# Three of sixteen token tiles through all experts instead of two, in bursts of one tile and four expert blocks

## The diff under test

Three tiles of a group go through all experts, so 13 of 16 are gathered in seven groups (52 cycles). A burst now takes one tile and four expert blocks (the same 512 columns), so a group has 96 bursts and 96 sets where it had 64 and 64. A cycle has four places for pieces where it had two; twenty of the 52 cycles use up to four, the others up to two or three. The ring has eight slots; the convolution weights (448 KB a layer), formerly resident, are written to DRAM at the start and streamed back a layer at a time. TensorE's spare matmuls (`keep_busy`) go, and the four scaled rows of a slot are summed in TensorE's accumulator, which shortens the end of a tile on VectorE.

```diff
-RING = 7
+RING = 8
...
-GTILES = 14
+GTILES = 13
...
-GROUP = 2 * P
-BURSTS = NKEY // 2
+DTILES = 3
+GROUP = DTILES * P
+
+BLOCKS = 4
+BURSTS = DTILES * NKEY // BLOCKS
...
+PLACES = ("first", "third", "fourth", "second")
...
+LIGHT = (0, 9, 10, 11, 12, 21, 22, 23, 24, 33, 34, 35, 36, 45, 46, 47, 48, 49, 50, 51)
+FULL = tuple(c for c in range(52) if c not in LIGHT)
...
+BODY = dict(sizes=(4, 3, 3, 3), dense=(1, 2, 3), copies=(12, 24, 36),
...
+            sets=spots(range(21, 25), "third", "fourth") + spots(range(25, 33), "second")
+            + spots(range(33, 37), "third", "fourth") + spots(range(37, 45), "second")
+            + spots(range(45, 49), "third", "fourth") + spots((49, 50), "third", "fourth", "second")
+            + spots((51,), "third", "second"),
+            free=spots(LIGHT, *PLACES) + spots(FULL, "first", "second") + spots(range(1, 6), "third"),
+            end=(51, "fourth"))
+TAIL = dict(sizes=(4, 4, 4, 4), last=True, end=(60, "first"),
+            free=spots(range(8), "first") + spots(range(8, 60), "first", "second"))
...
-        dw = sb("dw", [P, LAYERS * TAPS, DIM])
+        dw = sb("dw", [P, 2, TAPS, DIM])
...
+            def load_dw(m, k):
+
+                sp.wait_ge(centred, at(2, m * 2 * LNS + 2 * (k + 1)))
+                sp.dma_start(dw[:, (k + 1) % 2, :, :], dw_d[(k + 1) % LAYERS]).then_inc(dw_in[(k + 1) % 2], 16)
+
+            def load_burst(q, i):
+                a = BLOCKS * i % NKEY
+                u = BLOCKS * i // NKEY * (P // STAGED)
+                if i >= 2:
+                    sp.wait_ge(gated_d, at(4, (q - 1) * BURSTS + (i - 1)))
+                sp.dma_start(mask[:, i % 2, :, :, :],
+                             masks_d[at(0, q - 1), :, u:u + P // STAGED, a:a + BLOCKS, :])\
+                  .then_inc(mask_in[i % 2], 16)
                 if i >= 2:
                     sp.wait_ge(burst_made, at(3, (q - 1) * BURSTS + (i - 1)))
...
-            def keep_busy(spare, times):
-
-                for _ in range(times):
-                    mm(spare[:, 0:INTER], ident[:, :], w1[:, 0, :], start=True, stop=True)
...
                 pe.wait_ge(scaled, at(27, q * GSLOTS + (slot + 4)))
-                mm(bank_u[:, :].rearrange("p (k d) -> p k d", d=DIM), ident[:, :],
-                   ring[:, slot % RING, ON_DVE:TOPK, DIM:2 * DIM], start=(head == 0), stop=(head == PH - 1))\
-                    .then_inc(row_summed, 1)
+                for k in range(ON_DVE, TOPK):
+                    last = mm(bank_u[:, 0:DIM], ident[:, :], ring[:, slot % RING, k, DIM:2 * DIM],
+                              start=(head == 0 and k == ON_DVE), stop=(head == PH - 1 and k == TOPK - 1))
+                last.then_inc(row_summed, 1)
...
-                for a in range(2):
-                    last = mm(bank_d[:, a * GROUP:(a + 1) * GROUP], down[:, i % 2, a, :], dense_q[:, :],
+                d = BLOCKS * i // NKEY
+                for a in range(BLOCKS):
+                    last = mm(bank_d[:, a * P:(a + 1) * P], down[:, i % 2, a, :], dense_q[:, d * P:(d + 1) * P],
                               start=True, stop=True)
                 last.then_inc(crossed, 1)
...
-                v.tensor_reduce(summed_t[:, :], bank_u[:, :].rearrange("p (k d) -> p d k", d=DIM), AX.X, ALU.add)\
-                    .then_inc(sum_read, 1)
                 after(s)
+                v.tensor_tensor(summed[:, :], summed_d[:, :], bank_u[:, 0:DIM], ALU.add).then_inc(sum_read, 1)
...
+            def prior(q, plan, c, place):
+                kind, i = plan.piece.get((c, place), (None, 0))
+                if kind == "sets":
+                    hot_rows(q, i)
...
+            def gated(q, plan, c, place):
+                kind, i = plan.piece.get((c, place), (None, 0))
+                if kind == "burst":
+                    gate_burst(q, i)
+                if kind == "sets":
+                    hot_rows(q, i + 1)
...
+            def added_up(q, plan, c, place):
+                kind, i = plan.piece.get((c, place), (None, 0))
+                if kind == "burst":
+                    add_burst(q, i)
```

More of the change, by code:

```diff
@@ L77, in __init__ @@
         self.front = {starts[b] - TILES * CHUNKS + st: (b, st)
[L78 to L82, removed]
+                      for b in range(1, QUAD if last else QUAD + 1) for st in range(STAGES)}
+        self.copies, self.soft = dict(zip(copies, range(DTILES))), dict(zip(soft, range(DTILES)))
         self.lists, self.extra, place = {}, {}, 0
@@ L93, in __init__ @@
                 place += 1
-        self.first = {c: ("sets", 2 * i) for i, c in enumerate(scatter)}
-        self.second = {c: ("turn", i) for i, c in enumerate(turns)}
+        self.piece = {at_place: ("turn", i) for i, at_place in enumerate(turns)}
+        for i, at_place in enumerate(sets):
+            assert at_place not in self.piece
+            self.piece[at_place] = ("sets", 2 * i)
         if self.burst:
[L99 to L107, removed]
+            assert end not in self.piece
+            self.piece[end] = ("end", 0)
+            spots = [(c, p) for c in range(self.cycles) for p in PLACES if (c, p) in free and (c, p) not in self.piece]
+            assert len(spots) >= BURSTS, len(spots)
+            order = [(c, p) for c in range(self.cycles) for p in PLACES]
+            for i, at_place in enumerate(spots[:BURSTS]):
+                assert order.index(at_place) < order.index(end)
+                self.piece[at_place] = ("burst", i)
@@ L109, in __init__ @@
         self.held, holder = {}, None
         for c in range(self.cycles):
[L111 to L115, removed]
+            for p in PLACES:
+                kind, i = self.piece.get((c, p), (None, 0))
+                for piece in ((kind, i), (kind, i + 1) if kind == "sets" else (None, 0)):
+                    if piece[0]:
+                        self.held[piece] = holder
+                        holder = (piece[0], piece[1] + 1)
@@ L117, in soft_place, with seat, stored @@
+    def seat(self, g):
+        if g < 0 or g == GTILES - 1 and not self.last:
+            return 2
+        return 0 if g == len(self.tiles) else g % 2
+    def stored(self, g):
+        return 0 if self.seat(g) == 2 else g // 2
     def soft_place(self, c):
@@ L123, with spots @@
 PLACED = 50
[L125 to L134, removed]
+LIGHT = (0, 9, 10, 11, 12, 21, 22, 23, 24, 33, 34, 35, 36, 45, 46, 47, 48, 49, 50, 51)
+FULL = tuple(c for c in range(52) if c not in LIGHT)
+def spots(cycles, *places):
+    return tuple((c, p) for c in cycles for p in PLACES if p in places)
+HEAD = dict(sizes=(4, 3, 3, 3), dense=(1, 2, 3), copies=(12, 24, 36),
+            listing=(14, 15, 16, 18, 26, 27, 28, 30, 38, 39, 40, 42), soft=(20, 32, 44),
+            turns=((20, "second"), (32, "second"), (44, "second")),
+            sets=spots(range(21, 29), "first", "second") + spots(range(33, 41), "first", "second")
+            + spots(range(45, 49), "first", "third", "second") + spots((49, 50), "first", "second"))
+BODY = dict(sizes=(4, 3, 3, 3), dense=(1, 2, 3), copies=(12, 24, 36),
+            listing=(14, 15, 16, 18, 26, 27, 28, 30, 38, 39, 40, 42), soft=(20, 32, 44),
+            turns=((21, "first"), (33, "first"), (45, "first")),
+            sets=spots(range(21, 25), "third", "fourth") + spots(range(25, 33), "second")
[6 more added lines that the diff above has]
+            free=spots(range(8), "first") + spots(range(8, 60), "first", "second"))
 class Count:
@@ L324, in build @@
         sum_read = sem("sum_read")
-        out_ready, out_free = sem("out_ready"), [sem("out_free0"), sem("out_free1")]
+        out_ready, out_free = sem("out_ready"), [sem(f"out_free{i}") for i in range(3)]
         dve_done = sem("dve_done")
@@ L386, in load_next @@
[L386 to L390, removed]
+                sp.dma_start(up[:, i % 2, :, :], t["up_b"][:, a:a + BLOCKS, :]).then_inc(experts_in[i % 2], 16)
             def store_set(q, u):
-                sp.wait_ge(set_copied, at(5, q * (2 * SETS) + 4 * (u + 1)))
+                sp.wait_ge(set_copied, at(5, q * (DTILES * SETS) + 4 * (u + 1)))
@@ L397, in store_end @@
                 sp.wait_ge(end_copied, at(6, q))
-                for d in range(2):
+                for d in range(DTILES):
                     if plan.last:
@@ L410, in place_ends, with piece_moves @@
                           .then_inc(end_placed, 16)
+            def piece_moves(q, plan, c, place):
+                kind, i = plan.piece.get((c, place), (None, 0))
+                if kind == "burst" and i + 2 < BURSTS:
+                    load_burst(q, i + 2)
+                if kind == "sets" and i % 4 == 2:
+                    store_set(q, i // 4)
+                if kind == "end":
+                    store_end(q, plan)
             def moves(q, plan):
                 if plan.burst:
-                    sp.wait_ge(set_stored, at(7, q * (16 * GROUP // STAGED)))
+                    sp.wait_ge(set_stored, at(7, q * (16 * STORES)))
@@ L415, in moves @@
```

(155 more changed lines are left out.)

254 lines of the change are left out of this document (112 added, 142 removed).

## The program it belongs to

```
h = conv front(x)                                # embedding, 8 x (depthwise conv, norm, MLP, residual), norm
h = h + linear_attention(layernorm(h))
q = layernorm(h)                                 # 16384 tokens x 128
s, idx = top_k(sub_scores(q), 8)                 # per head: two lists of 128 keys, 8 of each kept
best_s, best_pos = top_k(all 64 sums, 8)         # per head: 8 experts; index = a*128 + b
w_down, w_up = w_down_embed[indices], w_up_embed[indices]     # 8 heads x 8 experts, rows of 128
vals = gelu(q . w_down) * softmax(best_s)
out = h + sum over the 64 of vals * w_up
```

## The kernel as it stood

| what | value |
|---|---|
| time, median of 3 | 9506.46 us (9502.39 to 9507.19) |
| profiled execution: own time, span | 9532.29 us, 9530.5 us |
| PE, PEld busy | 7921.6 us (83%), 5856.2 us (61%) |
| DVE busy | 7192.1 us (75%) |
| ACT busy | 5596.1 us (59%) |
| POOL busy | 7081.0 us (74%) |
| DMA: software queue (gathers), hardware queue | 956.77 MB, 35.3% of 16 engines; 373.03 MB, 13.8% |
| chain that ended last | POOL 60%, issue 20%, PE 11%, DVE 6% |

### Profiler output for the unedited kernel

One profiled execution on the slowest core, in us unless ns is written; L12 is line 12 of the kernel. 1 busy time (PEld: TensorE's weight loads), 2 busy tenths in 40 slices (PEclk: granted clock), 3 DMA queues, 4 the chain that ended last, 5 costly groups with the idle time before them and its releaser, 6 DMA issues.

```text
span 9530.5 us, 146092 instructions
## 1 busy us (share of the span) xinstructions
PE 7921.6 (83%) x32094; PEld 5856.2 (61%) x32094; DVE 7192.1 (75%) x38094; ACT 5596.1 (59%) x10084; POOL 7081.0 (74%) x7318
## 2 busy tenths in 40 slices
PE   8878788888888888888888888888888888688863
PEld 6666565666656566665666656566665666456631
DVE  2677878787787877888778887877878777777665
ACT  3555565666656566565666656666665666556532
POOL 0777777777777777777777777777777777777777
PEclk8888899999999999999999989999999999889876
DMA  1334445555554555555555555545555555554543
GB/s 33 105 106 131 132 137 152 151 147 149 152 150 148 149 145 154 150 150 150 150 149 150 149 149 149 155 143 149 151 149 153 152 145 149 140 149 132 140 128 101
DMA packets 983202, 1339.57 MB, mean 141 GB/s; under 512 B 599121, under 2 KB 730578, under 8 KB 967570
## 3 DMA queue, kind: packets, MB, share of 16 engines
q0 software_dynamic: 350208, 956.77, 35.3%
q1 hardware_dynamic: 632082, 373.03, 13.8%
HBM read 1203.41 MB, written 126.62 MB: 140 GB/s over the span
## 4 chain that ended last, share of the span: by engine, by line
POOL 60%; issue 20%; PE 11%; DVE 6%; ACT 2%; DMA 1%; POOLq 1%; SPq 0%; DVEq 0%; ACTq 0%
POOL ring L489 60%; DVE ring L1402 1%; PE bank_a L566 1%; PE bank_c L566 1%; DMA ring<-in_experts,expert 1%; PE bank_u L685 1%; PE bank_c L598 1%; PE bank_b L578 1%; PE bank_d L706 1%; PE bank_s L653 1%; PE bank_a L607 1%; PE bank_b L607 1%; PE bank_d L724 0%; DVE half_u L1237 0%; PE bank_a L598 0%
## 5 line engine op out<-in xcount | busy, mean ns | idle before, releaser
L489 POOL DMA_INDIRECT ring<-in_experts,expert x7296 | 7078.4, 970 | 2436.2 <-issue 2398.7
L1402 DVE CUSTOM_DVE_ANT_0 ring<-ring,tok 128x128 f32<-128x128 f32 x7296 | 1619.8, 286 | 724.7 <-DMA ring<-in_experts,expert 704.9
L685 PE MATMUL bank_u<-ring,ident 128*128 128x512 f32 x1824 | 1050.5, 662 | 153.7 <-ACT ring L968 111.0
L968 ACT ACTIVATE ring<-ring,val 128x128 f32<-128x128 f32 x3648 | 1148.0, 390 | 46.3 <-DVE val L1416 46.2
L959 ACT ACTIVATE gelu<-dot 128x16 f32<-128x16 f32 x456 | 98.3, 216 | 1614.3 <-DVE dot L1402 1613.6
L1425 DVE SCALAR_TENSOR_TENSOR acc<-ring,val,acc 128x128 f32<-128x128 f32 x3192 | 903.4, 344 | 12.6 <-DVE val L1416 0.3
L566 PE MATMUL bank_a<-h,dw 128*128 128x256 f32 x3584 | 833.7, 384 | 9.6 <-issue 7.6
L566 PEld LDWEIGHTS bank_a<-h,dw 128*128 128x128 f32 x3584 | 690.9, 193 | 226.6 <-issue 132.6
L566 PE MATMUL bank_c<-h,dw 128*128 128x256 f32 x3584 | 815.9, 378 | 0.0
L706 PE MATMUL bank_d<-dense_q,down 128*128 128x256 f32 x1792 | 555.5, 437 | 296.5 <-DVE dense_acc L1358 225.6
L578 PEld LDWEIGHTS bank_b<-mean_w,square 128*128 128x128 f32 x3072 | 408.4, 203 | 542.8 <-ACT square L902 496.6
(11 more groups left out here) (199 smaller groups left out, 15837.3 us busy)
## 6 DMA issues: line engine op xcount, KB each, us to landing
ring<-in_experts,expert POOLq DMA_INDIRECT x7296
masks_d<-staged SPq DMA_DIRECT2D x112, 1024.0 KB
mask<-masks_d SPq DMA_DIRECT2D x224, 512.0 KB
down<-in_down_t SPq DMA_DIRECT2D x448, 128.0 KB
up<-in_up_b SPq DMA_DIRECT2D x448, 128.0 KB
out<-outt SPq DMA_DIRECT2D x114, 64.0 KB
xin<-in_x SPq DMA_DIRECT2D x32, 200.0 KB
w<-in_w SPq DMA_DIRECT2D x2, 1536.0 KB
```

Source lines behind the costliest of these rows:

```text
L489: pool.indirect_dma_start(ring[:, slot % RING, k, :], None, t["experts"], bass.IndirectOffsetOnAxis(ap=expert[:, g % 2, col:col + 1], axis=0),
L685: mm(bank_u[:, :].rearrange("p (k d) -> p k d", d=DIM), ident[:, :], ring[:, slot % RING, ON_DVE:TOPK, DIM:2 * DIM], start=(head == 0), st ...
L968: last = activate(up_row, up_row, ACT.Copy, scale=val[:, pair % 2, col:col + 1])
L1402: last = v.tensor_tensor_reduce(ring[:, r, k, 0:DIM], ring[:, r, k, 0:DIM], tok[:, g % 2, 0:DIM], 1.0, 0.0, ALU.mult, ALU.add, d[:, col:co ...
```

## Measured

New time over old: 1.2212, so slower.

The changed kernel takes 11607.78 us (median of four) against 9504.85 us: 1.2212 times as long, with a 95% interval of 1.2191 to 1.2233.

A forecast was written before the change was run, and what follows sets the result against it. VectorE's loop, not GpSimd, was to set the body: 20 to 30 us less in each of six groups and 80 us off the head gave 9250 to 9300 us; with part of the wait-filling gain, 9240 us (8970 to 9560).

The forecast's parts named there:

- 448 gathers less are 570 us at GpSimd's pace: GpSimd's gather stream: dropping 448 of 7296 gathers at 1.273 us each saves 570 us, giving about 8940 us if VectorE followed.
- 20 to 35 us more work a body group: VectorE in the body: added gates, sets and one-hot rows, less one tile's dot products, sums and short reductions, net 20 to 35 us.
- its loop was to need 1110 to 1125 us: VectorE's loop per body group, waits for ScalarE and TensorE included: up from 1089 us, over GpSimd's 1059 us for 52 cycles.
- the other waits stay as they were but for some new ones: VectorE's loop in the body: existing waits kept within its 1089 us, with some new waits inside the estimated 1110 to 1125 us.
- a gain from four places instead of two: Cycles of the body: four places can fill waits that VectorE's 873 busy us leave; part of that gain was taken.
- The stated way to the other side: Four-piece cycles pile up matmuls, gelus and 768 KB loads per burst; at 1185 us a body group, near 9690 us; slower: 0.21.
- Its supports: For the pile-up in the body: DMA share 0.53 already, and TensorE busy for 943 of 1100 us.

## Review

### Why the prediction was wrong

It forecast 9240 us (8970 to 9560), faster with a chance of 0.75; the kernel took 11607.78 us, 1.22 times the time before.

The main cause: in the body (the six groups in the loop) the waits of VectorE, ScalarE and TensorE for each other grew until their loop, and no longer GpSimd, set the pace. VectorE's work grew by 26 us a body group, its waits other than for gathers by 366 us (from 184 to 550), and the group went from 1144 to 1483 us. The loop had only 52 us of slack a group behind GpSimd; once that is used up, each microsecond of the loop is one of the kernel.

The largest part of it is the third tile's pieces: its bursts, which compute it with all experts, and its sets, which build the masks for that. With its 32 bursts a group left out the kernel took 11037 us and the body group was 96 us shorter; with its 32 sets left out as well, 10607 us and another 65 us. So its pieces cost 161 of the 339 us, twice what the 64 dropped gathers of a group save GpSimd (81 us at 1.273 us each). The other 178 us are there without them. With two tiles only and the old order of the instructions in a cycle a body group took 1213 us, 69 us over the kernel before; the new order made it 1269 us, 56 us more; the same 64 bursts and 64 sets packed into 52 cycles, up to four a cycle, made it 1322 us, 53 us more, although one tile less was gathered. The shares hold for this order of the steps.

Point by point:

- That 448 gathers less are 570 us at GpSimd's pace is true of GpSimd: its gathers still take 971 ns each, and in the tail, where bursts run without sets, the kernel keeps GpSimd's pace (1257 us for 63 cycles, 1275 before). But in the body it no longer set the pace: in one body group it waited 296 us for TensorE's row sums and 133 us for VectorE's indices.
- VectorE was to get 20 to 35 us more work a body group, and its loop was to need 1110 to 1125 us. The work was right: 26 us (908 to 934). The step that failed is the next one, that the other waits stay as they were but for some new ones. They went from 184 to 550 us a group. The group took 1483 us.
- Why they grew: a piece is a round trip through one PSUM bank and three engines that each work in program order. A burst costs the loop 3.0 us for 0.9 us of VectorE's work, a pair of sets 4.1 us for 2.2 us; a sum of busy times sees 65 of the 161 us. When bursts are packed four in a cycle, one follows the other at once: in one cycle with four bursts 4.18 us pass from one addition to the next, of which VectorE works 0.98. The 19 body cycles with four pieces take 32.2 us, against the 20.4 us that GpSimd's 16 gathers of a cycle took before, and the 27 with two take 26.5 us. In the head, cycles without pieces take 19.5 us and those with two pairs of sets 27.9 us.
- The prediction took a gain from four places instead of two, as they can fill waits. The runs show the opposite: four pieces a cycle lengthen it, as said. The order that came with the places costs too. With two tiles only and at most two pieces a cycle, the new order alone made the kernel 348 us slower than the old order (10271 and 9923 us). The prediction gave this order no term. In the new order the burst's gelu stands ahead of the norm's square root on ScalarE, its mask ahead of the reciprocal on VectorE, and a set's second matmul between the halves of a convolution on TensorE.
- The stated way to the other side (cycles with four pieces pile up) was the right mechanism, but 1185 us a body group was far too little. Its supports were not the cause: the DMA share of the body is 0.52, and was 0.53; TensorE is busy for 77% of the group instead of 86%. It waits too, but for a burst's loaded rows only 22.8 us a group.
- Not foreseen: the granted clock of TensorE fell from 0.94 to 0.84 in the body (1.0 would be the 2.4 GHz level throughout). The prediction said nothing of the spare matmuls that the change drops. With spare matmuls put into TensorE's gaps the whole span went from 0.835 to 0.888 (0.911 before the change) and the time fell by 238 us, so the clock is a smaller part, as far as it was brought back. Whether it fell for the missing spare matmuls or for the waiting isn't shown: with two tiles and the old order it was 0.88 in the body already. The 161 us of the third tile's pieces aren't the clock's: without its bursts the body's clock was 0.83, without its sets too 0.85.

What stays open: with the third tile's pieces left out the kernel still took 10607 us. There the other two tiles' pieces are packed three and four a cycle, and the nine cycles with four still take 33.4 us; an even spread of these was not tried, so the 53 us put down to packing are read from two runs that differ in the gathered tile and the third tile's preparation too. With two tiles and the old order 418 us stay over the kernel before, nearly all in the body, in a plan that is not quite that of before; the smaller matmuls, the streamed weights, the clock and that plan weren't told apart. The prices (order 348 or 360 us, table loads and gelu 338, clock 238, third tile 1001) were measured one at a time and overlap, so they aren't to be added up.

### What to carry to other kernels

Before work is moved off the engine that sets the pace, ask how much slack the next loop has (here 52 us of 1144, the wait for gathers) and price the moved work in that loop by its round trip, not by its busy time: here 3.0 us against 0.9. Here a loop of engines in program order that share one buffer slowed down with each added hand-over once its slack was gone, while VectorE's busy share fell from 79% to 63% and TensorE's from 86% to 77%; low shares were then no sign of room. Where slack was left, in the tail, two bursts a cycle cost nothing. The first wait to look at is the one that measures slack: if the change would use it up, each further microsecond is lost in full.

### What the runs showed of the hardware

- Matmuls that nothing reads shortened the kernel by 2%: 11608 to 11370 us, as the granted clock rose from 0.835 to 0.888, though TensorE's work in a body group went from 1137 to 1178 us.
- A load of ScalarE's table takes 1.28 us, also where the table was already the active one. The Trainium skill ("ScalarE: Activation LUTs", What ACT_TABLE_LOAD costs) gives 1283 ns for the load and 2.66 us in all with a drain, for a switch to a different set. The trace agrees with the load (1283 ns) and shows no such drain: where ScalarE waits for nothing else, 1.31 us pass from the end of the instruction before a load to the start of the one behind it. Leaving out 672 of them, and the gelu with them, was worth 338 us or 0.50 us each, so it seems that most of their time lay where ScalarE would have waited. No run shows it apart from the gelu.
